# Row tiles in the key and value projections of a two-layer gated cross-attention kernel, with later updates of x and of the experts' choice

**Profiler page.** One profiled execution on the slowest core, in us unless ns is written; L12 is line 12 of the kernel. 1 busy time (PEld: TensorE's weight loads), 2 busy tenths in 40 slices (PEclk: granted clock), 3 DMA queues, 4 the chain that ended last, 5 costly groups with the idle time before them and its releaser, 6 DMA issues.

```text
span 948.0 us, 21978 instructions
## 1 busy us (share of the span) xinstructions
PE 886.4 (94%) x8507; PEld 666.4 (70%) x8507; DVE 630.2 (66%) x1359; ACT 462.2 (49%) x941; POOL 91.0 (10%) x73
## 2 busy tenths in 40 slices
PE   4689999999978999999999979999999998879996
PEld 3467777777756988889888857777777775546553
DVE  3668888788852533333333567888888886377997
ACT  2345767676634421111121326657566563467884
POOL 0101101010100000000000100100001000014442
PEclk9779999999988999999999979999999998889999
DMA  5576766666662734444453364466653643000001
GB/s 134 98 167 131 155 141 146 140 145 140 147 150 75 232 116 167 143 146 166 134 163 116 73 129 89 94 119 143 146 116 77 114 80 61 2 1 1 18 18 35
DMA packets 92937, 105.96 MB, mean 112 GB/s; under 512 B 9089, under 2 KB 84287, under 8 KB 92735
## 3 DMA queue, kind: packets, MB, share of 16 engines
q1 hardware_dynamic: 89519, 102.61, 45.3%
q10 hardware_dynamic: 3316, 1.95, 0.9%
HBM read 57.10 MB, written 1.64 MB: 62 GB/s over the span
## 4 chain that ended last, share of the span: by engine, by line
PE 81%; DVE 12%; issue 3%; DMA 2%; ACT 1%; DVEq 0%; POOL 0%; SPq 0%
PE st_ps L946 11%; PE rows_ps L851 10%; PE o_ps L885 9%; PE st_ps L868 8%; PE st_ps L931 6%; PE rows_ps L931 6%; PE st_ps L744 5%; PE st_ps L745 4%; PE a_ps L805 4%; PE a_ps L807 4%; PE o_ps L799 3%; DVE rowmax L1290 2%; PE a_ps L834 2%; DVE expert_w L1559 2%; DVE expert_w L1580 2%
## 5 line engine op out<-in xcount | busy, mean ns | idle before, releaser
L1290 DVE TENSOR_REDUCE rowmax<-rows_ps 100x2 f32<-100x722 f32 x256 | 232.4, 908 | 79.6 <-PE rows_ps L851 75.4
L558 ACT ACTIVATE probs<-st_ps 128x400 f32<-128x400 f32 (+1 forms) x384 | 164.8, 505 | 107.2 <-PE st_ps L868 106.7
L851 PE MATMUL rows_ps<-stack 96*128 96x361 bf16 x512 | 127.9, 333 | 19.5 <-DVE rowmax L1290 18.4
L483 POOL TENSOR_TENSOR parts<-krest,parts 128x722 bf16<-128x722 f32 x32 | 47.5, 1483 | 733.8 <-ACT parts L531 733.8
L946 PE MATMUL st_ps<-expert_w,stack 128*100 x512 | 115.9, 379 | 0.0
L868 PEld LDWEIGHTS st_ps<-stack 99*128 99x128 bf16 x1536 | 87.6, 102 | 24.3 <-DMA stack<-mT 4.8
L868 PE MATMUL st_ps<-stack 99*128 99x100 bf16 x1536 | 97.6, 214 | 4.4 <-DMA stack<-mT 4.0
L946 PEld LDWEIGHTS st_ps<-expert_w,stack 128*100 128x100 f32 x512 | 83.1, 167 | 22.2
L626 ACT ACTIVATE stack<-stack 128x800 f32<-128x800 f32 x32 | 27.8, 870 | 144.2 <-DVE stack L1351 144.2
L851 PEld LDWEIGHTS rows_ps<-stack 96*128 96x128 bf16 x512 | 40.7, 101 | 74.0 <-DVE rowmax L1290 49.9
L885 PE MATMUL o_ps<-probs,v 128*32 128x100 f32 (+1 forms) x3072 | 92.0, 258 | 0.0
(11 more groups left out here) (166 smaller groups left out, 1347.9 us busy)
## 6 DMA issues: line engine op xcount, KB each, us to landing
stack<-parts SPq DMA_DIRECT2D x256, 172.9 KB, 4.4
stack<-in_e_w SPq DMA_DIRECT2D x21, 1024.0 KB, 5.1
parts<-in_e_w SPq DMA_DIRECT2D x11, 1024.0 KB, 5.2
expert_w<-in_e_w SPq DMA_DIRECT2D x16, 512.0 KB, 5.0
context<-in_ctx SPq DMA_DIRECT2D x32, 192.0 KB, 3.7
context<-in_ctx SPq DMA_DIRECT2D x32, 78.8 KB, 3.7
expert_w<-in_f_w SPq DMA_DIRECT2D x2, 1024.0 KB, 6.8
out_x<-x SPq DMA_DIRECT2D x16, 100.0 KB
```

Source lines behind the costliest of these rows:

```text
L558: act.activation(probs[c % P_BUFS][0:rows, kt, :], st_ps[0:rows, kt, 0:CHUNK * S], ACT.Exp, scale=SCALE).then_inc(exp_done, 1)
L851: last = pe.matmul(rows_ps[:, j, 0:SC], stack[r][0:SROWS, of_head(h, 0, 128)], stack[r][0:SROWS, of_head(h, S, SC)], start=True, stop=True)
L1290: dve.tensor_reduce(rowmax[:, i:NH:HG], rows_ps[0:S, :, 0:SC], AX.X, ALU.max).then_inc(rows_read, 1)
```

**Starting point.**

| what | before |
|---|---|
| time, median of 3 | 947.88 us |
| the profiled execution's own time | 950.09 us |
| its span | 948.0 us |
| TensorE busy | 886.4 us (94%) |
| TensorE weight loads | 666.4 us (70%) |
| VectorE busy | 630.2 us (66%) |
| ScalarE busy | 462.2 us (49%) |
| GpSimd busy | 91.0 us (10%) |
| mean granted TensorE clock | 0.962 of full speed |

**Computes.**

```python
x = x + tanh(g_xattn[0]) * xattn0(ln(x), ctx, mask, Wq, Wkv)      # no biases; masked rows of x
x = x + tanh(g_ffn[0])   * moe(ln(x), gate_w, w1, b1, w2, b2)     # 8 experts, best 2 of each batch
x = x + tanh(g_xattn[1]) * xattn1(ln(x), ctx, w_q, b_q, w_k, b_k, w_v, b_v, w_o, b_o)
x = x + tanh(g_ffn[1])   * fixed_point_ffn(ln(x), w1, b1, w2, b2)
# xattn: q = x@Wq+bq; k = ctx@Wk+bk; v = ctx@Wv+bv
#        out = softmax(q k^T / 4) v per head;  layer 1 then @ w_o + b_o
```

**Modification.** The 64 channels left over are loaded twice, side by side, so that their transpose fills all 128 partitions; the weights for them also stand twice. The second halves of the projections then take rows 0 to 63 for one tile and 64 to 127 for the other, and stand next to each other in the stream. The row of ones is gone; layer 1's biases for keys and values are added where ScalarE and VectorE read PSUM (keys), and to the turned attention output (values). In layer 0 the update of x and its statistics go to the next step, the maxima's parts are cut without other work between them; the experts' choice goes one step later, and ScalarE copies its logits. x comes in parts of 4 and 12 batches instead of 2 and 14, the second issued later, and step -1 stands ahead of the second root.

```diff
-        context = sb("context", [128, 2, 3, CC])
+        CW = CC + LO
+        context = sb("context", [128, 2, 3, CW])
...
+                    sp.dma_start(context[:, p, 0:2, CC:CW], whole[:, :, HI:CC]).then_inc(ctx_in[p], 16)
+                    sp.dma_start(context[0:KEYS[2], p, 2, CC:CW], rest[:, HI:CC]).then_inc(ctx_in[p], 16)
...
+                sp.dma_start(wkv_rows[:, :, CC:CW], wkv[:, :, HI:CC]).then_inc(wkv_in, 16)
...
-                    act.activation(ctxT[n % 2][0:LO, 1, :], a_ps[0:LO, 0, 0:SC], ACT.Copy).then_inc(cT_made, 1)
+                    act.activation(ctxT[n % 2][:, 1, :], a_ps[:, 0, 0:SC], ACT.Copy).then_inc(cT_made, 1)
...
+                    for g in range(G):
+                        last = act.activation(parts[n % 2][:, 0, g, S:SW], a_ps[:, g, 0:SC], ACT.Identity,
+                                              bias=bk1[:, g:g + 1])
...
+                    for g in range(G):
+                        last = act.activation(oT[:, g, :], a_ps[:, 1, g * S:(g + 1) * S], ACT.Identity,
+                                              bias=bv1[:, g:g + 1])
...
-                for part, batches in enumerate((slice(0, 2), slice(2, B))):
-                    act.dma_start(x[:, batches, :], ...)
+                load_x(0, slice(0, SOON))
                 root(0)
...
+                load_x(1, slice(SOON, B))
...
                 step(0, -2)
+                step(0, -1)
                 root(1)
...
+                def project_v(n, tiles):
...
+                    for kt in tiles:
+                        rows = KEYS[kt]
+                        pe.matmul(st_ps[0:rows, kt, 0:C], ctxT[n % 2][:, 0, kt * KSTEP:kt * KSTEP + rows], wv[:, 0, :],
+                                  start=True, stop=False)
+                    for kt in tiles:
+                        rows, half = KEYS[kt], slice(kt % 2 * LO, (kt % 2 + 1) * LO)
+                        pe.matmul(st_ps[0:rows, kt, 0:C], ctxT[n % 2][half, 1, kt * KSTEP:kt * KSTEP + rows],
+                                  wv[half, 1, :], start=False, stop=True).then_inc(v_ps, 1)
...
-                def project_k(n, g):
+                def project_k(n, part):
                     pe.wait_ge(cT_made, 2 * n + 2)
-                    pe.matmul(a_ps[:, g, 0:SC], wk[:, 0, g * 128:(g + 1) * 128], ctxT[n % 2][:, 0, :],
-                              start=True, stop=False)
-                    pe.matmul(a_ps[:, g, 0:SC], wk[0:LO + 1, 1, g * 128:(g + 1) * 128], ctxT[n % 2][0:LO + 1, 1, :],
-                              start=False, stop=True).then_inc(k_ps, 1)
+                    for g in range(G):
+                        if part == 0:
+                            pe.matmul(a_ps[:, g, 0:SC], wk[:, 0, g * 128:(g + 1) * 128], ctxT[n % 2][:, 0, :],
+                                      start=True, stop=False)
+                        else:
+                            half = slice(g * LO, (g + 1) * LO)
+                            pe.matmul(a_ps[:, g, 0:SC], wk[half, 1, g * 128:(g + 1) * 128], ctxT[n % 2][half, 1, :],
+                                      start=False, stop=True).then_inc(k_ps, 1)
...
-                    late = f - 1 if layer == 1 and f >= B + 1 else None
+                    late = f - 1 if finish and f > B * layer else None
...
-                    if finish and layer == 0:
-                        add_to_x(f, 1)
                     for piece in range(4):
                         if rows:
                             cut_max(b, piece)
-                        if finish and layer == 0 and piece + 2 < 5:
-                            add_to_x(f, piece + 2)
```

More of the change, by code:

```diff
@@ L85, in flamingo_kernel @@
         bq1 = sb("bq1", [128, G])
+        bk1 = sb("bk1", [128, G])
+        bv1 = sb("bv1", [128, G])
         wq, wk, wv = sb("wq", [128, G, C]), sb("wk", [128, 2, C]), sb("wv", [128, 2, C])
         gate_w = sb("gate_w", [128, G, E])
-        context = sb("context", [128, 2, 3, CC])
+        CW = CC + LO
+        context = sb("context", [128, 2, 3, CW])
         ctxT = [sb(f"ctxT{p}", [128, 2, SC]) for p in range(2)]
@@ L153, in flamingo_kernel @@
         wq_rows, wkv_rows, mask_f, gates, eb1_rows, fb1_rows, stats0, mask_u8 = carve(
-            (G * C, 2 * G * CC, S, 4, 128, 128, B * 6, S))
+            (G * C, 2 * G * CW, S, 4, 128, 128, B * 6, S))
         wq_rows = wq_rows.rearrange("p (g c) -> p g c", c=C)
-        wkv_rows = wkv_rows.rearrange("p (g c) -> p g c", c=CC)
+        wkv_rows = wkv_rows.rearrange("p (g c) -> p g c", c=CW)
         mask_f, eb1_rows, fb1_rows = mask_f[0:B, :], eb1_rows[0:E * FT, :], fb1_rows[0:FT, :]
@@ L306, in flamingo_kernel @@
         stored = sem("stored")
+        SOON = 4
         EXP = 3 * CHUNKS
@@ L338, in y_taken @@
             return 7 * (k // TOP) + 2 * (k % TOP) + 2
-        ROOTS = ((0, slice(0, 2)), (0, slice(2, B)), (1, GROUPS[0]), (1, GROUPS[1]),
+        ROOTS = ((0, slice(0, SOON)), (0, slice(SOON, B)), (1, GROUPS[0]), (1, GROUPS[1]),
                  (2, slice(0, 12)), (2, slice(12, B)), (3, GROUPS[0]), (3, GROUPS[1]))
@@ L348, in load_context @@
                     p, b = n % 2, n % B
[L349 to L352, removed]
+                    whole = t["ctx"][b, 0:2 * KSTEP, :].rearrange("(t p) c -> p t c", p=KSTEP)
+                    rest = t["ctx"][b, 2 * KSTEP:SC, :]
+                    sp.dma_start(context[:, p, 0:2, 0:CC], whole).then_inc(ctx_in[p], 16)
+                    sp.dma_start(context[0:KEYS[2], p, 2, 0:CC], rest).then_inc(ctx_in[p], 16)
+                    sp.dma_start(context[:, p, 0:2, CC:CW], whole[:, :, HI:CC]).then_inc(ctx_in[p], 16)
+                    sp.dma_start(context[0:KEYS[2], p, 2, CC:CW], rest[:, HI:CC]).then_inc(ctx_in[p], 16)
                 def preset_ones(r):
@@ L399, in _ @@
                 sp.dma_start(wq_rows, t["Wq"].rearrange("(g p) c -> p g c", p=128)).then_inc(wq_in, 16)
-                sp.dma_start(wkv_rows, t["Wkv"].rearrange("(g p) c -> p g c", p=128)).then_inc(wkv_in, 16)
+                wkv = t["Wkv"].rearrange("(g p) c -> p g c", p=128)
+                sp.dma_start(wkv_rows[:, :, 0:CC], wkv).then_inc(wkv_in, 16)
+                sp.dma_start(wkv_rows[:, :, CC:CW], wkv[:, :, HI:CC]).then_inc(wkv_in, 16)
                 load_context(0)
@@ L432, in _ @@
                     sp.dma_start(tile[0:HI, 0, :], w[0:HI, :]).then_inc(later_in, 16)
-                    sp.dma_start(tile[0:LO, 1, :], w[HI:CC, :]).then_inc(later_in, 16)
-                sp.dma_start(wk[LO:LO + 1, 1, :], t["b_k"].unsqueeze(0)).then_inc(later_in, 16)
-                sp.dma_start(wv[LO:LO + 1, 1, :], t["b_v"].unsqueeze(0)).then_inc(later_in, 16)
+                    for i in range(2):
+                        sp.dma_start(tile[i * LO:(i + 1) * LO, 1, :], w[HI:CC, :]).then_inc(later_in, 16)
                 sp.dma_start(wq[:], t["w_q"].rearrange("(g p) c -> p g c", p=128)).then_inc(later_in, 16)
-                sp.dma_start(bq1[:], t["b_q"].rearrange("(g p) -> p g", p=128), allow_slow_non_contiguous=True)\
-                    .then_inc(later_in, 16)
+                for tile, bias in ((bq1, t["b_q"]), (bk1, t["b_k"]), (bv1, t["b_v"])):
+                    sp.dma_start(tile[:], bias.rearrange("(g p) -> p g", p=128), allow_slow_non_contiguous=True)\
+                        .then_inc(later_in, 16)
                 sp.wait_ge(st_made, EXP * B)
@@ L526, in first_k @@
                             act.wait_ge(stacked[(n - 2) % RING][half], filled(n - 2, half))
-                    act.activation(parts[n % 2][:, 0, :, S:SW], a_ps[:, :, 0:SC], ACT.Copy).then_inc(k1_made, 1)
+                    if n < B:
+                        act.activation(parts[n % 2][:, 0, :, S:SW], a_ps[:, :, 0:SC], ACT.Copy).then_inc(k1_made, 1)
+                        return
+                    if n == B:
+                        act.wait_ge(later_in, 10 * 16)
+                    for g in range(G):
+                        last = act.activation(parts[n % 2][:, 0, g, S:SW], a_ps[:, g, 0:SC], ACT.Identity,
+                                              bias=bk1[:, g:g + 1])
+                    last.then_inc(k1_made, 1)
                 def second_k(n):
@@ L562, in read_oT @@
                     act.wait_ge(oT_ps, n - B + 1)
-                    act.activation(oT.rearrange("p g s -> p (g s)"), a_ps[:, 1, 0:G * S], ACT.Copy)\
-                        .then_inc(oT_made, 1)
+                    for g in range(G):
+                        last = act.activation(oT[:, g, :], a_ps[:, 1, g * S:(g + 1) * S], ACT.Identity,
+                                              bias=bv1[:, g:g + 1])
+                    last.then_inc(oT_made, 1)
                 def exp_logits(r):
@@ L587, in step @@
                         max_rows(m)
-                    if s == 14 and layer == 0:
-                        send_choice(0)
                     if project:
@@ L595, in step @@
                         read_v(b, 2)
+                    if s == 13 and layer == 0:
+                        act.wait_ge(logits_ps, 1)
```

(102 more changed lines are left out.)

**Estimate beforehand.** The prediction took TensorE to bound the attention stretches. From 947.9 us it took 28 for row tiles after new waits, 4 for the start and 1 for the later choice: 915 us, range 906 to 929.

**Outcome.** Change in run time: -0.48%.

The kernel after takes 943.38 us (median of 6 runs, 940.91 to 946.74), the kernel before in the same comparison 948.08 us (6 runs). The ratio is 0.9952, 95% interval 0.9931 to 0.9973: about 4.7 us faster, where 33 had been forecast. The interval leaves out 1, so the small gain is real.

A forecast was written before the change was run, and what follows sets the result against it.

The forecast's parts named there:

- TensorE bounds the attention: Attention stretches: TensorE is the bound, 99.12 of 100 us busy, VectorE 84.96; a step repeats every 15.34 us.
- Row tiles overlap: Projections' second halves: paired on opposite row halves, they save 0.61 + 0.43 = 1.04 us a step, 33 us in 32.
- The evidence for overlap: Weighted sums: 24 column-tile matmuls of 100 columns in 0.72 us, 0.30 ns a column; row tiles might do the same.
- 15% of the tiles' gain: Attention steps: 15% taken off for waits that appear, with VectorE at 13.0 us of 14.3, leaving 28 us gained.
- 4 us from the reordered start: Start: TensorE's 7.33 us wait for a ScalarE copy moves behind later work; VectorE's statistics stay first, so 4 us.
- the extra copy does hold the start: Start, part of the strongest opposite case: Wkv's extra copy in small pieces delays it; 951 us in all, slower given 0.04.
- 1 us from the later choice of experts: Experts' choice, one step later: removes about 1 us.

**Why the prediction was wrong.**

The main cause of the measured outcome: the row tiles saved almost nothing, because each passage from full-height to half-height tiles and back costs TensorE about 0.3 us, and a step has three such passages. They are worth some 2 us in all instead of 33. The reordered start gave 6.9 us, and layer 1's new bias reads took 6.8.

- **TensorE bounds the attention.** Right: it is still busy 98.33 of 100 us there, and each 0.27 us taken off its stream shortened a step by 0.24 to 0.28. But VectorE, whose maxima it needs, is close behind: in three busy steps of each layer TensorE now waits 0.26 or 0.40 us for them, where it waited nothing before.
- **Row tiles overlap, so that the halves paired off cost one half instead of two: 1.04 us a step and 33 us in all.** This is the step that failed. The overlap is real: the pair of key halves holds TensorE for 0.82 us where two alone had held 1.22 (twice 0.61), and the first two value halves 0.64 where two had held 0.86. But the forecast priced only the tiles and not what borders on them. At each visit the row ahead holds 0.09 to 0.10 us more, and the halves 0.17 to 0.21 us more than their columns: 0.30 for the keys, 0.30 for the first two value tiles, 0.26 for the third, which had nothing to overlap with and so only pays. Together 0.86 us of the 1.04, which leaves 0.18 a step. With every half made full-height by zero weights an undisturbed step grew by 0.16 us in layer 0 and 0.19 in layer 1: the same size by another way. Even that is not had in every step. In the four steps of each layer that also turn x for the part behind the attention, the kernel without tiles is 0.02 to 0.29 us quicker, and over 24 steps at full clock, twelve of each layer, the tiles bring 1.7 us. With only the lone third half made full-height a step shrank by 0.24 to 0.28 us and the kernel took 930.94 us; with the key halves apart, two visits and no overlap, an undisturbed step grew by 0.84 to 0.92 and the kernel took 966.24 us.
- **The evidence for overlap, the weighted sums' column tiles**, was sound, and it held the price of a passage too. The forecast took their duration, 0.72 us, over 24 matmuls; from start to start they hold 0.65 us, and 48 of them in the same kernel hold 1.17. So 24 more cost 0.52 us, and the first 24 cost 0.13 more than that. The row ahead holds 0.63 us where it holds 0.54 ahead of full tiles. Together a visit costs 0.22 us, in the trace of before:

```profile
237.13 0.72 PE L885 MATMUL o_ps<-probs,v 128*32 128x100 f32 x24
237.78 0.48 PE L851 MATMUL rows_ps<-stack 96*128 96x361 bf16 x2
...
241.29 1.24 PE L885 MATMUL o_ps<-probs,v 128*32 128x100 f32 x48
242.46 0.70 PE L744 MATMUL st_ps<-wv,ctxT 128*128 128x256 f32 x2
```

- **15% of the tiles' gain, 5 us, lost to new waits.** Too small. The reads that carry layer 1's key and value biases are split in two, and TensorE waits for the value one at the output projection, 0.27 us in one step and 4.0 us in all. Without the biases a step of layer 1 took 16.45 us instead of 16.88 and the kernel 936.63 us instead of 943.38: 6.8 us. The waits for the row maxima in the busy steps, 2 us in all, come on top. Why those steps become longer than without tiles stays open.
- **4 us from the reordered start, where a 7.33 us wait for a ScalarE copy moves behind later work.** Right in kind, too small: with the start put back the kernel took 950.31 us, 6.9 more. The wait fell to 0.8, as forecast. Not foreseen was that Wkv would land sooner: TensorE waited 4.3 us for it before, 7.0 with its extra copy and the old start, and 0.7 with the new one, which issues most of x later. So the extra copy does hold the start, as the forecast feared, and the new order more than makes up for it. Part was given back: the next wait, 3.8 us, is for the first keys and queries to be stacked.
- **1 us from the later choice of experts** wasn't tried alone, nor were x's later update and the uncut maxima. In the traces the step in which the choice stood fell from 17.32 to 15.36 us, and to 15.62 without tiles, so together these are worth more than 1. Without tiles the twelve steps of layer 0 at full clock take 186.58 us against 189.36 before: 2.8 us that owe nothing to tiles.

The sum: 1.7 (tiles, over 24 of the 32 steps) + 2.8 (the rest of layer 0) + 6.9 (start) - 6.8 (biases) = 4.6 us, against 4.7 measured. So close an agreement is luck, as the runs of the kernel after alone spread over 5.8 us. The tiles' term in particular doesn't show in whole time: without tiles the kernel took 940.89 us, with them 943.38, the runs overlapping. The half-clock stretches near 30 to 70 us and 545 to 575 us differ in length from kernel to kernel (granted clock over 30 to 50 us: 0.67 after, 0.83 without tiles; over 545 to 575 us: 0.77 and 0.89) and move the time by more than the term; what sets their length stays open.

As for the mechanism: the trace shows that around the half-height keys the weights of the other tile height are not loaded under a running matmul (no load for 0.51 us, then a load that starts within 0.02 us of its own matmul), while between full-height tiles they are (a load 0.30 us ahead of its matmul). That the kept-back loads are what holds TensorE is a reading of the trace; that the passage costs time is what the runs show. The Trainium skill, "TensorEngine Tiling (Array Packing)", section Key Properties, says that changing the tiling mode, not merely the tile, drains TensorE. By that rule each visit should cost the same whether its halves overlap or not, and the traces agree: 0.28 to 0.30 us for a lone key half and for the pair, and 0.26 for the lone value half.

**What to carry to other kernels.**

Price small array tiles by visits, not by tiles: columns saved by overlap, less about 0.3 us for each passage into the small tiles and out again, so put as many of them as possible side by side and leave a lone one at full height, with zero weights if need be. Where a trace has short and long runs of the same tiles, their difference gives the price of a tile and the rest that of the passage. Moving a bias out of the matmul isn't free where its reader sits on the path. Judge a change in steady steps by the distance between equal marks in the trace, since clock stretches at the edges moved the whole time here by as much. But add up all the steps: the quiet ones alone would have put the tiles here at 5.6 us, while all of them together give some 2.

**What the runs showed of the hardware.**

- At a granted clock of 1.00, 64 rows, 256 columns of float32, alone between full-height tiles: 0.61 us; 65 or 128 rows: 0.43. 64 rows, 361 columns: 0.80; 65 rows: 0.61. Fewer rows made a matmul slower. The weight load itself is no longer (means of 184 to 192 ns at 64 rows after, of 196 to 199 at 65 and 128 rows before).
- Tiles of 96, 99 and 100 rows next to tiles of 128 show no such cost: twelve score matmuls of 99 rows ahead of full-height keys hold 0.54 us.
- The same twelve ahead of the weighted sums' column tiles hold 0.63 us, as ahead of row tiles, and the first 24 of those tiles 0.13 us more than the next 24 (0.65 and 1.17 us for 24 and 48). So a passage into column tiles costs about 0.22 us by the trace of before. It was not tried by itself.
